# Distance matmuls over 128 rows, the upper 112 of them zero, in place of 16

### Which function is being tuned?

```python
s = x @ w_se.T + b_se                                   # 3 numbers per node
sq = jnp.sum(s * s, axis=-1)
dist = sq[:, :, None] + sq[:, None, :] - 2.0 * jnp.einsum('bnd,bmd->bnm', s, s)
A = jnp.exp(-dist) * mask                               # mask is the adjacency
msg = jax.nn.relu(x @ w_msg.T + b_msg)
x_nmp = jnp.einsum('bnm,bmd->bnd', A, msg)
# gates: x_in = [x_conv, x_nmp] @ w_ih.T, x @ w_hh.T, sigmoid, tanh, update, layer norm
```

### Which lines change?

`Lr` and `Rr` get 128 partitions. GpSimd clears both once, after it clears `ss`; VectorE waits for that before it writes the first 16 rows of the first batch entry, and writes only those 16 rows, as before. The line of the distance matmul is unchanged, but its operands now have 128 rows, so it multiplies 112 rows of zeros as well.

```diff
-    Lr = f.p.sb("Lr", [LR, N], F32R)
-    Rr = f.p.sb("Rr", [LR, N], F32R)
+    Lr = f.p.sb("Lr", [P, N], F32R)
+    Rr = f.p.sb("Rr", [P, N], F32R)
...
             nc.gpsimd.memset(ss[:, :, :], 0.0).then_inc(hs, 1)
+            for rows_of in (Lr, Rr):
+                nc.gpsimd.memset(rows_of[:, :].bitcast(F32), 0.0).then_inc(hs, 1)
...
-            if not first(b):
+            if first(b):
+                v.wait_ge(hs, 3)
+            else:
                 v.wait_ge(d_m, 16 * b)
-            nc.vector.scalar_tensor_tensor(Lr[:, sl], vlo[:, :], rows[:, 1:2], vt[:, 0, :], ALU.mult, ALU.add).then_inc(lr_r, 1)
-            nc.vector.scalar_tensor_tensor(Rr[:, sl], vlo[:, :], rows[:, 4:5], vt[:, 1, :], ALU.mult, ALU.add).then_inc(lr_r, 1)
+            nc.vector.scalar_tensor_tensor(Lr[0:LR, sl], vlo[:, :], rows[:, 1:2], vt[:, 0, :], ALU.mult, ALU.add).then_inc(lr_r, 1)
+            nc.vector.scalar_tensor_tensor(Rr[0:LR, sl], vlo[:, :], rows[:, 4:5], vt[:, 1, :], ALU.mult, ALU.add).then_inc(lr_r, 1)
```

### Where does the old version spend its time?

How to read it: one execution, slowest core, us unless ns; L and a number is a source line. 1 busy time by engine, 2 the same in 40 slices (tenths; PEclk the granted TensorE clock), 3 DMA queues, 4 the chain that set the end, 5 groups by cost and what they waited for, 6 DMA issues and landing times.

```text
span 382.8 us, 4510 instructions; the slowest of 8 cores (376.2 to 382.8 us)
## 1 busy us (share of the span) xinstructions
PE 345.7 (90%) x1565; PEld 260.2 (68%) x1565; DVE 295.8 (77%) x535; ACT 145.7 (38%) x245; POOL 35.4 (9%) x57
## 2 busy tenths in 40 slices
PE   2999956978999999779997999998999999999992
PEld 0365755756888877448864686786787777778882
DVE  1418658898987798899999775897767777886885
ACT  1276835263337223420465534216223432331211
POOL 0123000000113002000000000000000000000343
PEclk9999968896999899969999999999899999999998
DMA  7999970000078606404556412102212221010110
GB/s 203 268 306 297 321 171 2 0 0 0 29 115 145 126 1 94 70 2 142 187 164 174 131 40 72 41 15 83 69 44 81 84 82 57 15 41 27 44 42 27
DMA packets 23247, 36.49 MB, mean 95 GB/s; under 512 B 2328, under 2 KB 15064, under 8 KB 23224
## 3 DMA queue, kind: packets, MB, share of 16 engines
q1 hardware_dynamic: 19080, 30.62, 26.8%
q0 software_dynamic: 3856, 5.51, 9.0%
q10 hardware_dynamic: 288, 0.08, 0.1%
HBM read 26.76 MB, written 4.19 MB: 81 GB/s over the span
## 4 chain that ended last, share of the span: by engine, by line
PE 59%; DVE 25%; issue 8%; ACT 4%; DMA 2%; POOL 0%; POOLq 0%; DVEq 0%; SPq 0%; ACTq 0%
PE f_pY L83 38%; PE f_pT L83 6%; DVE Dlo L632 4%; PE f_pH L83 3%; PE f_pY L907 3%; DVE Alo L1472 3%; PE f_pY L927 2%; PE f_pH L1635 2%; ACT E L1321 2%; DMA w<-in_l_w 2%; PE f_pY L917 1%; PE f_pT L1614 1%; PE f_pY L936 1%; DVE y L733 1%; DVE rz L1494 1%
## 5 line engine op out<-in xcount | busy, mean ns | idle before, releaser
L83 PE MATMUL f_pY<-Dhi,whi 128*128 128x512 f32 x140 | 59.9, 428 | 8.4 <-DVE wlo L657 4.0
L83 PE MATMUL f_pY<-Dlo,whi 128*128 128x512 f32 x140 | 59.0, 421 | 0.0
L83 PE MATMUL f_pY<-Dhi,wlo 128*128 128x512 f32 x140 | 58.4, 417 | 0.0
L83 PEld LDWEIGHTS f_pY<-Dhi,whi 128*128 128x128 f32 x140 | 28.7, 205 | 18.5 <-issue 5.8
L1466 DVE TENSOR_TENSOR E<-E,adj 128x512 f32<-128x512 f32 x32 | 22.2, 694 | 22.4 <-ACT E L1321 22.3
L466 ACT CAST Dhi<-Dt 128x1036 fp32r<-128x1036 f32 x18 | 18.2, 1056 | 48.9 <-DVE Dt L689 20.5
L83 PEld LDWEIGHTS f_pY<-Dhi,wlo 128*128 128x128 f32 x140 | 28.8, 205 | 7.0
L83 PEld LDWEIGHTS f_pY<-Dlo,whi 128*128 128x128 f32 x140 | 28.8, 205 | 6.5
L1357 ACT ACTIVATE th<-rz 128x512 f32<-128x512 f32 x16 | 10.1, 632 | 56.5 <-DVE rz L1494 56.5
L83 PE MATMUL f_pY<-Ahi,msgh 128*128 128x512 f32 x64 | 26.6, 416 | 4.4 <-DVE Alo L1472 4.4
L632 DVE TENSOR_TENSOR Dlo<-Dt,Dhi 128x1036 fp32r<-128x1036 f32 x18 | 21.4, 1233 | 6.7 <-ACT Dhi L466 6.7
(11 more groups left out here) (235 smaller groups left out, 808.2 us busy)
## 6 DMA issues: line engine op xcount, KB each, us to landing
adj<-in_adjT SPq DMA_DIRECT2D x32, 256.0 KB, 2.9
w<-in_l_w SPq DMA_DIRECT2D x10, 512.0 KB, 11.9
even<-in_conv_w SPq DMA_DIRECT2D x2, 1152.0 KB, 19.8
x<-in_x SPq DMA_DIRECT2D x4, 512.0 KB, 18.8
odd<-in_conv_w SPq DMA_DIRECT2D x2, 1024.0 KB, 20.9
y<-xlo POOLq DMA_DIRECT2D x4, 512.0 KB, 6.6
n_x<-x_scratch SPq DMA_DIRECT2D x16, 128.0 KB, 2.3
out<-outt SPq DMA_DIRECT2D x16, 128.0 KB, 1.9
```

The lines of the kernel that those rows point to most:

```text
L83: last = nc.tensor.matmul(out, a, b, start=start and k == 0, stop=stop and k == len(steps) - 1)
```

### How long did it take before?

| what | value |
|---|---|
| time, median of 3 runs | 383.23 us (381.79 to 384.33) |
| profiled execution, its own time | 384.66 us |
| span on its slowest core (core 3) | 382.8 us; the eight cores 376.2 to 382.8 us |
| TensorE matmul busy | 345.7 us, 90% |
| TensorE weight load busy | 260.2 us, 68% |
| VectorE, ScalarE, GpSimd busy | 295.8, 145.7, 35.4 us |
| distance matmuls (line 1635) | 32, mean 493 ns, first 181.5 us, last 330.6 us |
| share of line 1635 in the chain that ended last | 2.0% |
| distance matmuls in that chain, three in a row | start at 219.65, 223.82, 229.99 us |
| idle time of weight loads just before line 1635, no releaser shown | 9.8 us in 26 times |
| GpSimd clears `ss` (64 x 1024) | starts at 157.0 us, 0.95 us |
| first write of `Lr` on VectorE | 170.93 us |

### What happened to the run time?

New time over old: 0.9888, so faster.

| | before | after |
|---|---|---|
| time, median of 20 runs each | 386.47 us (381.79 to 388.57) | 381.04 us (379.10 to 385.19) |
| ratio, 95% interval | | 0.9888 [0.9857, 0.9919] |
| profiled execution, its own time; span of its slowest core | 384.66 us; 382.8 us | 381.03 us; 379.2 us |

The ratio is 4.3 us of 386.47 us, with an interval of 3.1 to 5.5 us. The three runs shown ahead of the prediction lie at the low end of the 20 of before, so the ratio, not the difference to 383.23 us, is the size of the effect.

A forecast was written before the change was run, and what follows sets the result against it. TensorE was taken as the bound from about 205 to 345 us, VectorE and ScalarE close behind. Of at most 18 x 0.40 = 7.2 us, the loop catching about half of what is freed, likely 4.7 us: 378.5 us, 8 in 10 between 374.5 and 382.5.

The forecast's parts named there:

- The price of a visit: TensorE, about 205 to 345 us: a 16-row distance matmul costs 0.40 us over three plain steps, all saved with 128 rows.
- what sets it apart is its 16 rows: Distance matmul on TensorE: its row count causes the longer steps; if something else does, the time stays at 383 us.
- the zero rows cost nothing: Distance matmul: the zero rows add nothing, since the 128-row neighbours run at 0.23 us.
- the clears cost nothing: Two GpSimd clears: about 1 us each, ending near 160 us, over 10 us before the first write of `Lr`.
- How much of it reaches the end: Chain that ended last: some 18 of 32 distance matmuls, at most 7.2 us; 3.6 to 7.2 us saved, likely 4.7 us.
- the loop of VectorE and ScalarE: Later chain, exponential to exponential: 9.95 us per two steps against TensorE's 10.34; catches about half of the 0.80 us freed.
- The other side: TensorE waits more often for VectorE, its granted clock falls, matmuls run at half pace: 386 us.

### Why was the prediction nearly right, and where it was not?

A visit is one distance matmul, or two in a row, among the other matmuls of TensorE; there are 29. The main cause of the measured 4.3 us (ratio 0.9888, interval 0.9857 to 0.9919): a matmul of 16 rows among matmuls of 128 rows costs TensorE about 0.4 us more than a plain one, and with 128 rows it costs nothing extra. The time fell mainly where TensorE set the pace, 3.3 of 3.4 us on one core in 9 of the 29 visits. With the same tiles and clears but only 16 rows read, the ratio to before was 1.000, with 64 rows 0.998; with 96 rows the time was 382.84 us beside 387.74 us, and the steps were those of the change.

- **The price of a visit, 0.40 us by three steps of 0.33, 0.43 and 0.33 us against 0.23: right.** After the change the steps are 0.23 to 0.24 us. The reason was put as "what sets it apart is its 16 rows"; the runs make that sharper: 16 and 64 pay alike, 96 and 128 pay nothing.
- **That the zero rows cost nothing: right.** The 128-row matmul starts 0.23 us after its neighbour, and its neighbour 0.23 us after it.
- **That the clears cost nothing: right.** They took 0.94 and 0.95 us on GpSimd, from 157.3 us of the span on, and the first write of `Lr` came at 170.4 us.
- **How much of it reaches the end: the size came out (4.7 us forecast, 4.3 us measured), by a step that was wrong, so that the agreement is in part luck.** (The 381.04 us lie 2.5 us above the 378.5 us forecast because the 383.23 us of three runs that it started from were 3.2 us under the median of 20.) The prediction counted some 18 of 32 matmuls on the chain that ended last, 7.2 us at most, and had about half of each caught by the loop of VectorE and ScalarE, evenly, as 10.34 us for two steps of TensorE against 9.95 us of the loop. The 9.95 us were one of the shorter pairs: four pairs of steps in a row on core 1 before take 10.54, 9.94, 12.28 and 9.94 us, 10.7 us in the mean. So in the last stretch, from step 6 of entry 1 to the end, the loop was already slower than TensorE and caught all, not half; ahead of it the loop caught almost nothing. The gain came stretch by stretch. From step 11 of entry 0 to step 6 of entry 1 the time fell by 3.3 us for nine visits, 0.36 us each. Before that, ten visits gave 0.3 us on the same core and up to 1.0 us on others; TensorE's weight loads waited there for VectorE's `Alo` for 4.8 us before and 7.8 us after. Behind it ten visits gave nothing: the last stretch took 98.32 us before and 98.42 us after.
- **Why nothing in the last stretch: shown.** With 128 rows in the last nine distance matmuls alone, TensorE gained 0.4 us per visit and lost it all at one wait for VectorE, 1.95 us idle, and at the lower clock behind it, a step of 9.92 in place of 6.94 us; the stretch took 98.35 us. With VectorE's mask cut from 0.69 to 0.19 us a step, the same rows saved 3.0 us in that stretch, and 7.8 us in all on that core. In the two kernels of the comparison the exponentials of the loop keep the same steps throughout, 48.21 and 48.20 us for nine.
- **What the profile before already said.** Between 283 and 311 us the chain that ended last had exponentials, masks, splits and gate arithmetic, and not one distance matmul (slowest core), so the visits there could have been counted as zero; and the nine visits ahead of it, where the chain was nearly all TensorE, as full, 9 x 0.40 = 3.6 us. The first stretch would still have been counted too high, since the chain had distance matmuls there, and VectorE next behind them: ten visits gave 0.3 us on a core without a clock fall, 1.5 us on the same core once the mask was cut.
- **The other side, that TensorE would wait more, its clock fall and the time rise to 386 us: half of it happened, without the cost.** TensorE does wait more, but in the changed kernel the granted clock stayed at full from 272 to 366 us on all eight cores. With the late nine matmuls alone at 128 rows the granted clock went down to 0.50 after the long wait, and the stretch still took 98.35 us, since the loop set its end.

One place looks like an exception: on the slowest core the chain of before ran on TensorE again from 311.7 to 320.8 us, with two distance matmuls in it, and the change still gave nothing there. The steps of the exponentials speak against an exception: they are the same before and after through that place too (the 48.21 and 48.20 us), so the loop kept the pace. ScalarE's instruction just ahead of the exponential at 320.85 us had waited 3.95 us for VectorE's `rz`; that TensorE is in the chain there only by the releaser that the profile inferred is likely, and was not tried by itself. Not settled: why the first stretch gave 0.2 us on some cores and 1.0 us on others.

### What carries over to other kernels?

Look at the steps between starts around a matmul whose operands have fewer rows than its neighbours'; if they are longer on both sides, fill the rows up with zeros, cleared once (here 96 and 128 rows cost nothing extra, 64 did not suffice). Price the gain stretch by stretch along the chain that ended last: a visit counts in full where TensorE is the chain, and not at all where another engine's loop is level with it, however busy TensorE looks. Measure such a loop over many steps: one short pair made it look faster than TensorE, the mean was slower. To learn how much a second engine holds back, shorten that engine's operation in both kernels and see whether the difference between them grows.

### What did the runs show of the hardware?

The row count works in steps: 16 and 64 rows paid the same extra steps to the hundredth of a microsecond, 96 rows none. The weight load of the 16-row operand took 181 ns and that of the 128-row one 187 to 188 ns, so the extra is not the load's own length.

The granted clock of TensorE fell early in entry 1 (between its first distance matmul and that of step 6, the third stretch) on some cores and not on others, with the same program. Before, core 4, then core 1 at the same place (from us to us, us, PE busy, PEld busy, DVE, ACT, POOL, PEclk, DMA share, GB/s):

```profile
264.00:266.00 2.00, 1.10 (x4) 0.29 (x2) 0.47 (x1) 1.45 (x3) 0.00 (x0) 1.00 0.49 150
266.00:268.00 2.00, 1.12 (x3) 0.93 (x4) 2.00 (x5) 0.62 (x1) 0.00 (x0) 0.72 0.41 125
268.00:270.00 2.00, 2.00 (x6) 1.16 (x4) 1.86 (x7) 0.00 (x0) 0.00 (x0) 0.50 0.14 53
```

```profile
261.00:263.00 2.00, 0.72 (x3) 0.28 (x2) 0.85 (x2) 1.21 (x3) 0.00 (x0) 1.00 0.70 186
263.00:265.00 2.00, 1.50 (x6) 1.05 (x6) 2.00 (x6) 0.50 (x1) 0.00 (x0) 1.00 0.50 142
265.00:267.00 2.00, 2.00 (x14) 1.67 (x14) 1.78 (x8) 0.00 (x0) 0.00 (x0) 1.00 0.06 4
```

Both had TensorE idle for about 1.8 of the first 4 us shown; on core 4 the clock then stood at 0.50, the lower of its two levels (1.2 and 2.4 GHz), for 3.4 us (266.9 to 270.3 us) and the stretch to step 6 took 26.72 us, on core 1 25.21 us. It fell there on five of the eight cores in the profiled execution before and on three after, so up to 1.5 us of a core's span is that, and not the change.
